# Graph layers: ScalarE issues the loads of queries and of sums, with first targets laid out by pass

**Profiler page.** The page is one execution under the profiler, slowest core; times in us unless marked ns, Lnnn a source line. Parts: engine busy times, 40 slices in busy tenths (PEclk is TensorE's granted clock), DMA queues, the critical chain, the costliest instruction groups (busy, mean ns, idle before and its releaser), DMA issues.

```text
span 4038.5 us, 96472 instructions
## 1 busy us (share of the span) xinstructions
PE 3025.8 (75%) x21419; PEld 2873.3 (71%) x21419; DVE 2497.8 (62%) x8742; ACT 1004.0 (25%) x2034; POOL 2918.3 (72%) x3061
## 2 busy tenths in 40 slices
PE   5688877777777777777847777777777777777776
PEld 3677777777777777777737777777777777777775
DVE  7366666666666666666635666666665656666666
ACT  4122222222222222222212222222222222222222
POOL 2777777777777777777737777777777777777773
PEclk8667677777677777777756766677777777776777
DMA  5333333333333333333323333333333333333332
GB/s 166 115 88 93 94 92 92 93 90 93 93 90 91 92 93 89 93 95 92 96 59 111 92 87 89 90 89 85 91 87 89 88 89 91 88 88 87 89 90 63
DMA packets 341068, 371.49 MB, mean 92 GB/s; under 512 B 197539, under 2 KB 239652, under 8 KB 340485
## 3 DMA queue, kind: packets, MB, share of 16 engines
q0 software_dynamic: 97472, 199.82, 18.8%
q10 hardware_dynamic: 132288, 126.30, 11.2%
q1 hardware_dynamic: 110854, 41.50, 4.0%
HBM read 329.25 MB, written 38.04 MB: 91 GB/s over the span
## 4 chain that ended last, share of the span: by engine, by line
SPq 73%; issue 19%; PE 4%; DVE 4%; DMA 1%; ACT 0%; ACTq 0%; POOL 0%; DVEq 0%; POOLq 0%
SPq L407 51%; SPq L402 15%; SPq L418 4%; PE q_bank L626 1%; SPq L413 1%; SPq L429 1%; PE e_bank L617 1%; PE acc_bank L636 0%; DVE c_ssq L983 0%; PE t_bank L610 0%; SPq L417 0%; PE hid_bank L578 0%; DMA sums<-zeros 0%; DVE attr L1006 0%; DVE c_ssq L1010 0%
## 5 line engine op out<-in xcount | busy, mean ns | idle before, releaser
L506 POOL DMA_INDIRECT kv<-kv_table,src_slot x3046 | 2895.3, 951 | 1056.3 <-issue 1047.2
L626 PE MATMUL q_bank<-q_win,onehot_t 80*128 80x64 f32 x6272 | 1093.3, 348 | 635.4 <-issue 443.7
L626 PEld LDWEIGHTS q_bank<-q_win,onehot_t 80*128 80x128 f32 x6272 | 1036.4, 258 | 709.7 <-issue 632.2
L617 PE MATMUL e_bank<-we_sb,attr 128*128 128x128 f32 x3136 | 694.2, 392 | 152.8 <-DVE prod L1165 133.7
L617 PEld LDWEIGHTS e_bank<-we_sb,attr 128*128 128x128 f32 x3136 | 619.4, 293 | 170.8 <-issue 169.8
L780 ACT CAST onehot_t<-t_bank 80x1024 f32<-80x1024 bf16 x393 | 396.0, 1008 | 1319.9 <-PE t_bank L610 1245.1
L636 PE MATMUL acc_bank<-msg,onehot_f 128*80 128x68 f32 x6272 | 658.6, 273 | 48.0 <-ACT onehot_f L791 48.0
L636 PEld LDWEIGHTS acc_bank<-msg,onehot_f 128*80 128x80 f32 x6272 | 633.6, 190 | 48.6 <-ACT onehot_f L791 48.6
L1177 DVE TENSOR_TENSOR prod<-prod,q_bank 128x512 f32<-128x512 f32 x392 | 269.6, 688 | 534.2 <-PE q_bank L626 530.7
L1200 DVE TENSOR_TENSOR msg<-kv,msg 128x192 f32<-128x192 f32 (+2 forms) x1176 | 319.8, 327 | 307.1 <-ACT msg L785 295.8
L1165 DVE TENSOR_TENSOR prod<-kv,e_bank 128x512 f32<-128x512 f32 (+1 forms) x392 | 263.0, 671 | 323.5 <-DMA kv<-kv_table,src_slot 284.4
(11 more groups left out here) (129 smaller groups left out, 2162.3 us busy)
## 6 DMA issues: line engine op xcount, KB each, us to landing
sp_kv<-kv_table SPq DMA_DIRECT2D x8192, 0.5 KB
attr<-in_edge_attr_t ACTq DMA_DIRECT2D x396, 256.0 KB
kv<-kv_table,src_slot POOLq DMA_INDIRECT x3046
act_kv<-kv_table ACTq DMA_DIRECT2D x2048, 0.5 KB
sums<-carry ACTq DMA_DIRECT2D x392, 21.2 KB
q_win<-q_table SPq DMA_DIRECT2D x392, 20.0 KB
sums<-zeros SPq DMA_DIRECT2D x8, 850.0 KB, 6.7
nsum<-sums SPq DMA_DIRECT2D x94, 68.0 KB
```

The source lines that it names most:

```text
L506: nc.gpsimd.indirect_dma_start(out=kv[:, s, t, :], out_offset=None, in_=kv_table[l][:, :], in_offset=bass.IndirectOffsetOnAxis(ap=src_slot ...
L617: last = pe.matmul(e_bank[:, t::TILES // 2, :], attr[:, s, t * P:(t + 1) * P], we_sb[:, l, :], start=True, stop=True)
L626: last = pe.matmul(q_bank[:, t, :], onehot_t[:, s % 2, t, :], q_win[:, s % 2, :], start=True, stop=True)
```

**Old kernel.**

| what | before |
|---|---|
| median of 3 runs (lowest to highest) | 4046.97 us (4041.52 to 4048.59) |
| profiled execution's own time | 4040.36 us |
| span of that execution | 4038.5 us, 96472 instructions |
| busy: TensorE, VectorE | 3025.8 us (75%), 2497.8 us (62%) |
| busy: ScalarE, GpSimd | 1004.0 us (25%), 2918.3 us (72%) |
| chain that ended last, by engine | SyncE's queue 73%, issue 19% |
| in it, SyncE's queue by line | row fetches L407 51%, their registers L402 15%, query loads L418 4%, first targets L413 1%, loads of sums L429 1% |
| issues of SyncE | 8192 rows of 0.5 KB, 392 query windows of 20.0 KB, 94 loads of sums of 68.0 KB |

**Task.**

```python
h = relu(layernorm(x))
for l in range(2):
    K, V, Q = h @ WK[l], h @ WV[l], h @ WQ[l]
    Eh    = edge_attr @ WE[l]
    s     = sum_per_head(K[src] * Q[dst] * Eh) / 4
    score = exp(clip(s, -5, 5))
    wV    = segment_sum(V[src] * score, dst)
    Z     = segment_sum(score, dst)
    h1    = layer_norm(h + (wV / (Z + 1e-6)) @ WO[l] + bO[l])
    h     = layer_norm(h1 + relu(h1 @ W1[l] + b1[l]) @ W2[l] + b2[l])
return x + h
```

**Modification.** ScalarE now issues the loads of query windows and of sums; SyncE keeps the row fetches in these layers. A window of group `n + 2` is loaded once the queries of group `n` are spread. The first targets are laid out on the host, eight places to a pass (seven used), in a small table of their own, and ScalarE reads them once a pass; before, SyncE read four of them a pass for the windows and ScalarE read one per group for its write of sums. Three scratch tiles of the general path for unusual inputs, which isn't taken here, now share the memory of `onehot_f`.

```diff
+        firsts_all = sb("firsts_all", [1, (ITERS + 1) * FIRSTS], I32)
...
-            def load_pass(l, t, j, first_round=False, last_round=False, fetch=True):
-
-                i = ROUND * t + j
-                _, firsts = nc.values_load_multi_w_load_instructions(
-                    base_all[0:1, bass.ds(RING * i, RING)], engines=[mybir.EngineType.SP], min_val=0, max_val=NP_ - 1,
-                    skip_runtime_bounds_check_because="a group's first target is a node, so below N")
+            def fetch_pass(l, t, j, first_round=False, last_round=False):
                 for s in range(RING):
-                    sp.wait_ge(query_spread, done(l * GROUPS + 4 * i + s - 2))
-                    sp.dma_start(q_win[:, s % 2, :], q_table[l][bass.ds(firsts[s], WIN), :]).then_inc(q_win_loaded[s % 2], 16)
-                    if s == 0 and not (first_round and j < LAG):
-                        load_nsum(l, i - LAG, l * GROUPS + 4 * i - 2)
-                    if fetch:
-                        fetch_rows(l, t, j, s, first_round, last_round)
+                    fetch_rows(l, t, j, s, first_round, last_round)
...
+            def load_firsts(i):
+                _, firsts = nc.values_load_multi_w_load_instructions(
+                    firsts_all[0:1, bass.ds(i * FIRSTS, FIRSTS - 1)], engines=[mybir.EngineType.Activation],
...
-            def write_sums(l, g, s, n, first_write=False):
+            def write_sums(l, first, s, n, first_write=False):
 
                 act.wait_ge(group_summed, done(n))
                 nc.scalar.copy(carry[:, s % 2, :], acc).then_inc(carry_ready, 1)
-                _, (first,) = nc.values_load_multi_w_load_instructions(
-                    base_all[0:1, bass.ds(g, 1)], engines=[mybir.EngineType.Activation], min_val=0, max_val=NP_ - 1,
...
+            def load_window(l, first, s, n):
+
+                act.wait_ge(query_spread, done(n - 2))
+                act.dma_start(q_win[:, s % 2, :], q_table[l][bass.ds(first, WIN), :]).then_inc(q_win_loaded[s % 2], 16)
+
+            def load_nsum(l, j, written, w=PAIR):
+                act.wait_ge(sums_written, 16 * (written + 1))
+                act.wait_ge(attn_ready, done(l * ITEMS + j - 1))
+                act.dma_start(nsum[:, 0:w], window_rows(sums[l], j * PAIR, w)).then_inc(nsum_loaded, 16)
...
                             if edges:
                                 copy_onehot_t(s + 1, n + 1)
-                                if fetch:
+                                if not (last and s >= 2):
+                                    load_window(l, firsts[s + 3], s, n + 2)
+                                if first and s == 0:
+                                    load_nsum(l, i - LAG, l * GROUPS + 4 * i - 2)
+                                if not last:
                                     fetch_rows(l, t, RING * j + s)
                                 exp_scores(s, n)
...
-                                    write_sums(l, 4 * i + s - 1, s - 1, n - 1, start and s == 1)
+                                    write_sums(l, firsts[s], s - 1, n - 1, start and s == 1)
...
+                    firsts = load_firsts(0)
+                    for s in range(2):
+                        load_window(l, firsts[s + 1], s, l * GROUPS + s)
```

More of the change, by code:

```diff
@@ L90 @@
 assert GATHER_PASSES == ROUND
+FIRSTS = 8
 PIECES = ((0, 3), (3, 6), (6, 8))
@@ L96, in done, with gnn @@
     return n + (CREDIT + 1)
-def gnn(nc, x, src, sp_src, act_src, dst, base, edge_attr_t, wkvq, we, wo, bo, g1, be1, w1, b1, w2, b2, g2, be2, out):
+def gnn(nc, x, src, sp_src, act_src, dst, base, firsts, edge_attr_t, wkvq, we, wo, bo, g1, be1, w1, b1, w2, b2, g2, be2, out):
     ctx = ExitStack()
@@ L209, in gnn @@
         g_dup = sb("g_dup", [P, 4])
-        g_bc = sb("g_bc", [P, P])
-        g_same = sb("g_same", [P, P])
-        g_tmp = sb("g_tmp", [P, P])
+        flat_onehot_f = onehot_f[:].rearrange("p s t c -> p (s t c)")
+        g_bc, g_same, g_tmp = (flat_onehot_f[:, k * P:(k + 1) * P] for k in range(3))
         g_msg = sb("g_msg", [P, SW])
@@ L352, in _ @@
             sp.dma_start(sp_all[:], sp_src.unsqueeze(0)).then_inc(indices_loaded, 16)
+            sp.dma_start(firsts_all[:], firsts.unsqueeze(0)).then_inc(indices_loaded, 16)
             sp.dma_start(act_all[:], act_src.unsqueeze(0)).then_inc(indices_loaded, 16)
@@ L370, in _ @@
             sp.wait_ge(q_pad_zeroed, 16 * L)
-            sp.wait_ge(indices_loaded, 80)
+            sp.wait_ge(indices_loaded, 96)
             with sp.Fori(0, CHUNKS) as c:
@@ L408, in fetch_rows, with load_nsum @@
                             .then_inc(sp_kv_fetched[l][tile % 2], 16)
-            def load_pass(l, t, j, first_round=False, last_round=False, fetch=True):
-                i = ROUND * t + j
-                _, firsts = nc.values_load_multi_w_load_instructions(
-                    base_all[0:1, bass.ds(RING * i, RING)], engines=[mybir.EngineType.SP], min_val=0, max_val=NP_ - 1,
-                    skip_runtime_bounds_check_because="a group's first target is a node, so below N")
-                for s in range(RING):
-                    sp.wait_ge(query_spread, done(l * GROUPS + 4 * i + s - 2))
-                    sp.dma_start(q_win[:, s % 2, :], q_table[l][bass.ds(firsts[s], WIN), :]).then_inc(q_win_loaded[s % 2], 16)
-                    if s == 0 and not (first_round and j < LAG):
-                        load_nsum(l, i - LAG, l * GROUPS + 4 * i - 2)
-                    if fetch:
-                        fetch_rows(l, t, j, s, first_round, last_round)
[L424 to L427, removed]
+            def fetch_pass(l, t, j, first_round=False, last_round=False):
+                for s in range(RING):
+                    fetch_rows(l, t, j, s, first_round, last_round)
+            def load_nsum(l, j, w=PAIR):
                 sp.wait_ge(attn_ready, done(l * ITEMS + j - 1))
@@ L445, in _ @@
                     for j in range(ROUND):
-                        load_pass(l, 0, j, first_round=True)
+                        fetch_pass(l, 0, j, first_round=True)
                         if j == 0:
@@ L450, in _ @@
                         for j in range(ROUND):
-                            load_pass(l, t, j)
+                            fetch_pass(l, t, j)
                     for j in range(ROUND):
-                        load_pass(l, ROUNDS - 1, j, last_round=True)
-                    load_pass(l, ROUNDS, 0, fetch=False)
-                    load_nsum(l, LAST, (l + 1) * GROUPS, QUAD)
+                        fetch_pass(l, ROUNDS - 1, j, last_round=True)
             with sp.Else():
@@ L467, in _ @@
                     with sp.Fori(0, LAST) as j:
-                        load_nsum(l, j, None)
-                    load_nsum(l, LAST, None, QUAD)
+                        load_nsum(l, j)
+                    load_nsum(l, LAST, QUAD)
         @block.gpsimd
@@ L490, in wait_kv_table @@
                     pool.wait_ge(kv_stored, 16 * (l * ITEMS + 1))
-            pool.wait_ge(indices_loaded, 80)
+            pool.wait_ge(indices_loaded, 96)
             nc.gpsimd.tensor_scalar(sp_all[:], sp_all[:], float(ROW_BYTES), None, ALU.mult).then_inc(sp_bytes_ready, 1)
@@ L716, in _ @@
                         pe.matmul(e_bank[:, 0, :], g_attr[:], we_sb[0:D, l, 0:D], start=True, stop=True)
-                        pe.transpose(acc_bank[:, 0:P], g_bc[:], ident[:]).then_inc(g_projected, 1)
+                        pe.transpose(acc_bank[:, 0:P], g_bc, ident[:]).then_inc(g_projected, 1)
                         pe.wait_ge(g_msg_ready, n + 1)
-                        pe.matmul(q_bank[:].rearrange("p t d -> p (t d)")[:, 0:SW], g_same[:], g_msg[:],
+                        pe.matmul(q_bank[:].rearrange("p t d -> p (t d)")[:, 0:SW], g_same, g_msg[:],
                                   start=True, stop=True).then_inc(g_summed, 1)
@@ L791, in widen_onehot @@
                 nc.scalar.copy(onehot_f[:, s % 2], onehot[:, s % RING]).then_inc(onehot_widened, 1)
-            def write_sums(l, g, s, n, first_write=False):
+            def load_firsts(i):
+                _, firsts = nc.values_load_multi_w_load_instructions(
+                    firsts_all[0:1, bass.ds(i * FIRSTS, FIRSTS - 1)], engines=[mybir.EngineType.Activation],
+                    min_val=0, max_val=NP_ - 1,
+                    skip_runtime_bounds_check_because="a group's first target is a node, so below N")
+                return firsts
+            def write_sums(l, first, s, n, first_write=False):
                 act.wait_ge(group_summed, done(n))
                 nc.scalar.copy(carry[:, s % 2, :], acc).then_inc(carry_ready, 1)
-                _, (first,) = nc.values_load_multi_w_load_instructions(
-                    base_all[0:1, bass.ds(g, 1)], engines=[mybir.EngineType.Activation], min_val=0, max_val=NP_ - 1,
-                    skip_runtime_bounds_check_because="a group's first target is a node, so below N")
                 if first_write:
@@ L821, in fetch_rows, with wait_tables @@
```

(39 more changed lines are left out.)

**Predicted.** GpSimd's gathers were taken to set the rate, unchanged. At most 4.6 us of buffer waits and a few us at the layer ends made about 5 us off 4,047 us: 4,042 us, between 4,024 and 4,060 us.

**After the run.** Run time stayed within half a per cent, down by 0.39%.

| what | before | after |
|---|---|---|
| median (lowest to highest), 6 runs each | 4043.7 us (4040.92 to 4048.59) | 4027.3 us (4026.2 to 4030.18) |
| ratio, 95% interval | | 0.9961 (0.9950 to 0.9971) |
| profiled execution: its time, its span | 4040.36, 4038.5 us | 4027.41, 4025.6 us |
| instructions | 96472 | 95435 |

The kernel is faster by 0.39%, 16.4 us by the medians and 12.9 us by the two spans. First the chain that ended last, and the queues, from the page of the kernel after.

The account below looks back on a forecast made before the run.

Parts of the forecast that it names:

- a way that it had ruled out: Query windows ahead of the gathers: their waits, 29.5 us of 800, go, but the gathers did not wait for them.
- GpSimd sets the rate in the steady part: Steady part of both layers: 3,046 gathers at 1.256 us make 3,826 us of the 4,038.5 us span, unchanged.
- The chain of waits: Names SyncE's queue with 73% of the span; read as a second stream paced almost equally to GpSimd's.
- SyncE would then wait for the messages that free its row buffers: SyncE's queue: after some 240 us of query loads, sums loads and registers move away, it waits for messages.
- The step that failed: GpSimd's gathers: they waited for a buffer that the messages free 15 times, so at most 4.6 us to gain.
- the waits for query windows could not reach the gathers: Query windows: their waits, 29.5 us of 800, go, but little reaches the end as gathers did not wait for them.
- Its term for the layer ends: Where the layers fill and drain: a small gain may remain, estimated at a few us.
- ScalarE's added issues and the saved register read cancel: ScalarE: added loads ahead of the exponential against one register read per pass, most of a 0.63 us gap; counted as cancelling.
- The feared other side: ScalarE's added issue, about 0.5 us per group, delays messages; 0.1 us exposed in 392 groups gives 4,086 us; slower: chance 0.20.

**Why the prediction was right or wrong.**

The forecast was 4,042 us with a range of 4,024 to 4,060; measured were 4,027.3 us, inside the range near its low end. The direction was right, the size wasn't: 5 us were forecast, 16.4 us came by the medians and 12.9 by the two spans. That the time lies inside is owed to the width of the range: no term of the forecast's sum could have given 12 us, and the largest part of the gain came by a way that it had ruled out.

The main cause: SyncE's stream of issues was slower than the gathers. It issues 21 or 22 rows a group and had the query windows, the sums and their registers on top; the work then went at 9.94 to 9.99 us a group in the middle of a layer, the gathers at 9.78. The query windows stood in that queue and came late: TensorE began to spread a group's queries some 2 us after SyncE had issued their window, group after group, and VectorE waited 530.7 us for spread queries (41.4 us after the change). VectorE's key products fell behind the gathers from 3 to 20 us within a layer, the ring of four groups filled, and the gathers stalled. With the change SyncE needs 9.0 us a group, and the products stay 3 us behind. Two runs show that it is SyncE's load: with windows and sums left on SyncE and only two row issues a group saved, at the price of some rows being others than the edges ask for, the old kernel took 4,023.35 us, as fast as the changed kernel beside it (4,023.8 us); with three more row issues a group, the changed kernel took 4,155.3 us.

- That GpSimd sets the rate in the steady part, with SyncE a second stream of almost equal pace, was near the truth and missed what counts: SyncE was 0.2 us a group, or 2%, slower. GpSimd set the rate alone only in the first third of each layer. The chain of waits, 73% SyncE's queue, named the right engine; its share doesn't tell the gain, as the gathers come next at 9.78 us a group. That SyncE would then wait for the messages that free its row buffers came true: 94.5 us in 17 waits from 600 to 1,800 us.
- The step that failed: that the gathers waited for a free buffer only 4.6 us, in 15 cases. That count holds only the waits that the profile could name. Seven stalls inside the layers, 6.1 us in sum beyond the usual distance of 1.25 us, stood under "issue", though each gather of over 1.6 us distance started 0.79 to 0.80 us after messages had ended. An average of 0.312 us against the usual 0.30 us, and a longest of 2.1 us, had said so.
- With it failed that the waits for query windows could not reach the gathers. They did, with a delay: late windows delayed the messages, and late messages held the ring's slots.
- Its term for the layer ends, an estimate of a few microseconds, had no mechanism behind it and was too small. The stalls at the starts of the layers fell by 4.4 us, as SyncE comes earlier to the zero fills that the first write of sums waits for, and the rest behind the last gather by 3.6 us. With the zero fills alone put off by ten issues the changed kernel took 4,033.3 us (0.9978 of the old kernel beside it, where the changed kernel had 0.9961), and the stalls rose from 3.3 and 4.1 us to 6.9 and 8.5 us from gather to gather. With the windows and their first targets back on SyncE it took 4,030.3 us (4,028.2 to 4,031.6), with stalls of 5.4 and 5.7 us at the starts and none inside; a repeat of the changed kernel beside it took 4,023.8 us (4,023.0 to 4,026.5). So about two thirds of the gain come without moving the windows.
- That ScalarE's added issues and the saved register read cancel was right in what it came to; neither is seen in the time. With the targets laid out by pass alone the old kernel took 4,044.3 us, ratio 1.0001, and the old kernel with two row issues saved, in which ScalarE does what it did before, is as fast as the changed one. ScalarE's exponential waited for its own issue 62.9 us of 800, 78.6 before.
- The feared other side, issues on ScalarE that delay the messages, didn't occur: no gather waited more than 0.3 us from 1,000 to 1,800 us.

What stays open: the share of the 3.6 us at the end that belongs to SyncE's lag and not to an ordinary spread between executions, since no run changed the end alone; and whether moving the windows alone, with the sums left on SyncE, would have been enough, which no run tried.

**What to carry to other kernels.**

When two streams feed one consumer, compare their paces per unit of work, not their busy shares: a stream 2% slower than the other is hidden by the ring at first, then sets the time. In the profile this is seen as a distance between producer and consumer that grows through a stage, and as an empty list of waits for the slow stream's queue. Ask too which of the queue's transfers is needed soonest: here the rows arrived in time, and a small window in the same queue, needed 2 us after its issue, carried the delay. A producer's stalls can stand under "issue"; the longest one in that line tells more than the total. And work that sits in a loaded queue ahead of a one-time task, such as a fill that a first write waits for, delays that task by its full length.

**What the runs showed of the hardware.**

- A row of 512 bytes costs SyncE 0.32 us from issue to issue, though the issue itself is 0.23 us; three more a group, with addresses worked out from a register's value, cost about 0.4 us each (1.2 us together). That is the kernel with rows fetched in halves.
- Reading 21 registers took SyncE 1.6 to 1.8 us; reading one on ScalarE between copy and write took 0.47 us by the median, and without it the gap fell from 0.63 to 0.21 us.
- A loop costs SyncE time. In the kernel before the lag fell again in the last 24 groups of each layer (20.6 to 16.7 us in the first), which are written out and not looped. Over 22 groups with the same 469 rows SyncE took 9.56 us a group there and 10.00 in the trip of the loop before. Of these 0.44 us, 0.11 are the 2.4 to 2.7 us that pass once per trip of 24 groups where the loop turns; most of the rest is arithmetic on registers, such as the line below, which stands in the looped groups alone. At 9.56 us SyncE is faster than the gathers, with all of its issues in place.

```profile
L402 SPq FUSED_REGOPS  x288: 55/60/98, 341.9 to 3736.9; - x144
```
